# Graph convolution with residual and layer norm: relu and residuals of layer 2 in one VectorE operation, transposes between the last products

**Trace summary.** One profiled execution on the slowest core, in us unless ns is written; L12 is line 12 of the kernel. 1 busy time (PEld: TensorE's weight loads), 2 busy tenths in 40 slices (PEclk: granted clock), 3 DMA queues, 4 the chain that ended last, 5 costly groups with the idle time before them and its releaser, 6 DMA issues.

```text
span 810.1 us, 10600 instructions
## 1 busy us (share of the span) xinstructions
PE 796.1 (98%) x3736; PEld 668.4 (83%) x3736; DVE 413.1 (51%) x446; ACT 349.4 (43%) x360; POOL 8.8 (1%) x14
## 2 busy tenths in 40 slices
PE   6999999999999999999999999999999999999996
PEld 6988888888888888888888888888888888888885
DVE  5743445444445444454434546454554646455463
ACT  6644434444344443444444344343434434443441
POOL 0000000000000000000000000000000000000000
PEclk9999999999999999999999999999999999999998
DMA  8655565545565555654556566566666656666640
GB/s 279 225 188 205 184 208 205 188 170 189 198 214 192 171 185 202 209 201 162 204 197 237 205 227 227 186 234 218 233 230 230 225 192 231 215 236 224 236 154 26
DMA packets 47791, 164.92 MB, mean 204 GB/s; under 512 B 5536, under 2 KB 6688, under 8 KB 47776
## 3 DMA queue, kind: packets, MB, share of 16 engines
q1 hardware_dynamic: 47488, 164.45, 59.2%
q10 hardware_dynamic: 288, 0.26, 0.1%
HBM read 156.31 MB, written 8.39 MB: 203 GB/s over the span
## 4 chain that ended last, share of the span: by engine, by line
PE 97%; DMA 1%; DVE 1%; SPq 0%; ACT 0%; issue 0%; ACTq 0%
PE acc L579 30%; PE acc L580 30%; PE acc L578 30%; PE rows L578 2%; PE rows L579 2%; PE rows L580 2%; DMA raw<-x_t 1%; PE rows L636 1%; DVE stats L443 0%; DVE chunk_lo L392 0%; DVE y_lo L392 0%; ACT norm L312 0%; ACT chunk_hi L251 0%; SPq L167 0%; SPq L217 0%
## 5 line engine op out<-in xcount | busy, mean ns | idle before, releaser
L392 DVE TENSOR_TENSOR chunk_lo<-raw,chunk_hi 128x1024 fp32r<-128x1024 f32 (+1 forms) x265 | 322.7, 1220 | 370.9 <-ACT chunk_hi L251 365.7
L251 ACT ACTIVATE chunk_hi<-raw 128x1024 fp32r<-128x1024 f32 x263 | 278.9, 1060 | 419.3 <-PE acc L580 415.5
L578 PE MATMUL acc<-chunk_hi,z_hi 128*128 128x512 f32 (+1 forms) x520 | 201.2, 387 | 0.0
L580 PE MATMUL acc<-chunk_hi,z_lo 128*128 128x512 f32 (+1 forms) x520 | 200.7, 386 | 0.0
L579 PE MATMUL acc<-chunk_lo,z_hi 128*128 128x512 f32 (+1 forms) x520 | 200.6, 386 | 0.0
L578 PE MATMUL acc<-chunk_hi,y_hi 128*128 128x512 f32 x512 | 199.3, 389 | 0.0
L579 PE MATMUL acc<-chunk_lo,y_hi 128*128 128x512 f32 x512 | 199.3, 389 | 0.0
L580 PE MATMUL acc<-chunk_hi,y_lo 128*128 128x512 f32 x512 | 199.2, 389 | 0.0
L580 PEld LDWEIGHTS acc<-chunk_hi,z_lo 128*128 128x128 f32 x520 | 97.7, 188 | 19.6
L578 PEld LDWEIGHTS acc<-chunk_hi,z_hi 128*128 128x128 f32 x520 | 97.7, 188 | 19.6
L579 PEld LDWEIGHTS acc<-chunk_lo,z_hi 128*128 128x128 f32 x520 | 97.7, 188 | 19.3
(11 more groups left out here) (59 smaller groups left out, 335.2 us busy)
## 6 DMA issues: line engine op xcount, KB each, us to landing
raw<-adj_t SPq DMA_DIRECT2D x256, 512.0 KB, 3.4
feat_raw<-x_t SPq DMA_DIRECT2D x8, 512.0 KB, 4.2
h_t<-act_t SPq DMA_DIRECT2D x8, 512.0 KB, 4.9
feat_raw<-h_t SPq DMA_DIRECT2D x8, 512.0 KB, 5.6
res_h<-h_t SPq DMA_DIRECT2D x8, 512.0 KB, 4.1
res_x<-x_t SPq DMA_DIRECT2D x8, 512.0 KB, 5.5
raw<-x_t SPq DMA_DIRECT2D x7, 512.0 KB, 5.1
out<-norm SPq DMA_DIRECT2D x14, 256.0 KB, 2.1
```

Source lines behind the costliest of these rows:

```text
L251: nc.scalar.activation(chunk_hi[c % RING][:], raw[c % RING][:], ACT.Copy).then_inc(hi_ready, 1)
L392: return nc.vector.tensor_tensor(out=out_lo, in0=src, in1=hi.bitcast(F32), op=ALU.subtract)
L578: nc.tensor.matmul(dst, sh, mh, start=start, stop=False, skip_group_check=resumed)
L580: return nc.tensor.matmul(dst, sl, mh, start=False, stop=stop, skip_group_check=resumed)
```

**Old kernel.**

| what | value |
|---|---|
| median of 3 runs (lowest to highest) | 812.38 us (811.99 to 812.46) |
| profiled execution: its own time, its span | 811.94 us, 810.1 us |
| mean granted TensorE clock (share of full speed) | 0.997 |
| busy: PE, VectorE (DVE), ScalarE (ACT), GpSimd (POOL) | 98%, 51%, 43%, 1% |
| chain of work that ended last | PE 97%, DMA 1%, DVE 1% |
| DMA, mean over the span | 204 GB/s |

**Computes.**

```python
def _graph_conv(feats, adj, W, b):          # adj 4096x4096, feats 4096x256, W 512x256
    agg = adj @ feats
    cat = jnp.concatenate([feats, agg], axis=-1)
    return jax.nn.relu(jnp.einsum('nd,df->nf', cat, W) + b)
h = _graph_conv(x, adj, W1, b1)
out = jax.nn.relu(_graph_conv(h, adj, W2, b2) + h)
return layernorm(x + out)                   # over the 256 features, eps 1e-5, all float32
```

**Modification.** In layer 2 ScalarE no longer reads `acc`. VectorE reads it from PSUM, takes the maximum with -b2 and adds x + h + b2, which is the same as relu(z + b2) + x + h. For that it forms -b2 once and adds b2 into `res_h`, in two operations of half the width. This stands after VectorE's split of chunk 2 of the next block, where the sum stood after chunk 3; ScalarE's stood after its rounding of chunk 2. TensorE's first products of a block of layer 2 now wait for VectorE's operation. In the last block the order of TensorE, VectorE and ScalarE changes, and the mean and variance of its tiles come from `bn_aggr`.

```diff
 # ScalarE
-                    if layer == 1 and not first and c == EVAC_AT:
-                        evacuate(1, b - 1)
...
-            for piece in range(2):
-                evacuate_piece(piece)
-            for piece in range(2):
-                normalize_tile(piece)
+            act.wait_ge(shift_ready, LAST + 1)
+            normalize_tile(0)
+            normalize_tile(1)
+            store_tile(1)
+            act.wait_ge(shift_ready, LAST + 2)
+            normalize_tile(3)
+            store_tile(3)
...
 # VectorE
             def add_residuals(b):
                 dve.wait_ge(res_landed, 2 * 16 * (b + 1))
-                nc.vector.tensor_tensor(out=res_h[:], in0=res_h[:], in1=res_x[:],
-                                        op=ALU.add).then_inc(both_ready, 1)
+                for half in range(HALVES):
+                    nc.vector.scalar_tensor_tensor(out=res_h[:, half, :], in0=res_h[:, half, :],
+                                                   scalar=bias2[:, half:half + 1],
+                                                   in1=res_x[:, half, :], op0=ALU.add,
+                                                   op1=ALU.add).then_inc(both_ready, 1)
+
+            def residual(half, at=slice(0, BLOCK)):
+                return nc.vector.scalar_tensor_tensor(out=act_t[:, half, at], in0=acc[:, half, at],
+                                                      scalar=minus_bias2[:, half:half + 1],
+                                                      in1=res_h[:, half, at], op0=ALU.max, op1=ALU.add)
 
             def residuals(b):
-                dve.wait_ge(both_ready, b + 1)
+                dve.wait_ge(both_ready, HALVES * (b + 1))
                 for half in range(HALVES):
-                    dve.wait_ge(act_ready, HALVES * blocks_before(1, b) + half + 1)
-                    nc.vector.tensor_tensor(out=act_t[:, half, :], in0=act_t[:, half, :],
-                                            in1=res_h[:, half, :], op=ALU.add).then_inc(resid_ready, 1)
+                    if half == 0:
+                        dve.wait_ge(half_done, blocks_before(1, b) + 1)
+                    else:
+                        dve.wait_ge(chunk_used, chunks_before(1, b) + CHUNKS)
+                    residual(half).then_inc(resid_ready, 1)
...
 # stats_piece: six small operations on the sums of bn_stats become
+                for j in range(piece * PAIR, (piece + 1) * PAIR):
+                    nc.vector.bn_aggr(last_stats[:, j, :], stats[:, j, :]).then_inc(pair_ready, 1)
+                dve.wait_ge(pair_ready, 3 * LAST + PAIR * (piece + 1))
+                nc.vector.tensor_scalar(var_eps[:, at], last_stats[:, at, 1], EPS, None,
+                                        ALU.add).then_inc(eps_ready, 1)
...
-                    if layer == 1 and not first and c == EVAC_AT + 1:
+                    if layer == 1 and not first and c == EVAC_AT:
                         residuals(b - 1)
...
-            for piece in range(2):
-                residuals_piece(piece)
-            for piece in range(2):
-                stats_piece(piece)
-            for piece in range(2):
-                normalize_piece(piece)
+            residuals_piece(0)
+            stats_piece(0)
+            residuals_piece(1)
+            shift_piece(0)
+            stats_piece(1)
+            shift_piece(1)
+            normalize_tile(2)
...
 # TensorE, aggregate(layer, b, c), at c == 0
-                        pe.wait_ge(act_ready, HALVES * (blocks_before(layer, b) - 1) + half + 1)
+                        if layer == 0 or isinstance(b, int) and b == 0:
+                            pe.wait_ge(act_ready,
+                                       HALVES * (blocks_before(layer, b) - 1) + half + 1)
+                        else:
+                            pe.wait_ge(resid_ready, HALVES * (b - 1) + half + 1)
...
+            def finish():
+                for c in range(PIECE_AT, CHUNKS):
+                    pe.wait_ge(lo_ready, chunks_before(1, LAST) + c + 1)
+                aggregate_piece(0, 0)
+                aggregate_piece(0, 1)
+
+                pe.wait_ge(piece_ready, 1)
+                aggregate_piece(1, 0)
+                turn_piece(0)
+                aggregate_piece(1, 1)
+                turn_piece(1)
...
-            aggregate_pieces()
-            for piece in range(2):
-                turn_piece(piece)
+            finish()
```

More of the change, by code:

```diff
@@ L73, in graph_resnorm_kernel @@
         bias2 = sb("bias2", [P, HALVES])
+        minus_bias2 = sb("minus_bias2", [P, HALVES])
+        last_stats = sb("last_stats", [P, TILES, 2])
         identity = sb("identity", [P, P])
@@ L82, in graph_resnorm_kernel @@
         shift = sb("shift", [P, TILES])
-        sb("gap", [P, 32])
+        sb("gap", [P, 16])
         z_hi = sb("z_hi", [P, KT, D], F32R)
@@ L123, in graph_resnorm_kernel @@
         both_ready = sem("both_ready")
+        minus_bias_ready = sem("minus_bias_ready")
         piece_done = sem("piece_done")
-        piece_relu_ready = sem("piece_relu_ready")
         piece_ready = sem("piece_ready")
@@ L234, in _ @@
                 load_block(1, b)
-            for pair in range(2):
-                j = pair * PAIR
+            for j in (0, PAIR):
                 sp.wait_ge(tile_norm_ready[j], 1)
-                sp.dma_start(out[LAST, pair, :, 0, :],
-                             norm[pair][:, 0, :]).then_inc(out_stored[pair], 16)
+                sp.dma_start(out[LAST, j // PAIR, :, 0, :],
+                             norm[j // PAIR][:, 0, :]).then_inc(out_stored[j // PAIR], 16)
             for pair in range(2):
@@ L285, in self_high, with evacuate @@
                 feat_high(feat_raw[:], self_split(layer, b))
-            def evacuate(layer, b):
-                bias = (bias1, bias2)[layer]
+            def evacuate(b):
                 for half in range(HALVES):
                     if half == 0:
-                        act.wait_ge(half_done, blocks_before(layer, b) + 1)
+                        act.wait_ge(half_done, b + 1)
                     else:
-                        act.wait_ge(chunk_used, chunks_before(layer, b) + CHUNKS)
+                        act.wait_ge(chunk_used, chunks_before(0, b) + CHUNKS)
                     nc.scalar.activation(act_t[:, half, :], acc[:, half, :], ACT.Relu,
-                                         bias=bias[:, half:half + 1]).then_inc(act_ready, 1)
+                                         bias=bias1[:, half:half + 1]).then_inc(act_ready, 1)
             def h_high(b):
@@ L300, in h_high, with normalize_tile, store_tile @@
                 feat_high(act_t[:], h_split(b))
[L302 to L312, removed]
+            def normalize_tile(j):
+                pair = j // PAIR
+                nc.scalar.activation(norm[pair][:, j % PAIR, :], tail_tile(j), ACT.Identity,
                                      bias=shift[:, j:j + 1],
                                      scale=rstd[:, j:j + 1]).then_inc(tile_norm_ready[j], 1)
+            def store_tile(j):
                 act.wait_ge(tile_norm_ready[j], 1)
-                act.dma_start(out[LAST, piece, :, 1, :],
-                              norm[piece][:, 1, :]).then_inc(out_stored[piece], 16)
+                act.dma_start(out[LAST, j // PAIR, :, j % PAIR, :],
+                              norm[j // PAIR][:, j % PAIR, :]).then_inc(out_stored[j // PAIR], 16)
             def normalize(b):
@@ L337, in split_block @@
                     if of_h is not None and c == EVAC_AT:
-                        evacuate(0, of_h)
+                        evacuate(of_h)
                     if of_h is not None and c == EVAC_AT + 1:
@@ L356, in act_t_free @@
                     act.wait_ge(h_stored, 16 * b)
-                if layer == 1 and first:
-                    act.wait_ge(h_stored, 16 * BLOCKS)
                 if layer == 1 and not first:
-                    act.wait_ge(turned, 2 * b)
                     act.wait_ge(out_stored[1], 16 * b)
@@ L415, in feat_low, with minus_bias @@
                 low(feat_lo[:], src, feat_hi[:]).then_inc(feat_lo_ready, 1)
+            def minus_bias():
+                dve.wait_ge(const_landed, 48)
+                nc.vector.tensor_scalar(minus_bias2[:], bias2[:], -1.0, None,
+                                        ALU.mult).then_inc(minus_bias_ready, 1)
             def add_residuals(b):
                 dve.wait_ge(res_landed, 2 * 16 * (b + 1))
-                nc.vector.tensor_tensor(out=res_h[:], in0=res_h[:], in1=res_x[:],
-                                        op=ALU.add).then_inc(both_ready, 1)
+                for half in range(HALVES):
[3 more added lines that the diff above has]
+                                                   op1=ALU.add).then_inc(both_ready, 1)
@@ L430, in residuals_piece @@
             def residuals_piece(piece):
-                at = slice(piece * PIECE, (piece + 1) * PIECE)
-                dve.wait_ge(both_ready, LAST + 1)
```

(33 more changed lines are left out.)

**Estimate beforehand.** The prediction took TensorE to bound the kernel: 812.4 before, plus 4.2 for seven boundary stalls of 0.6, minus 1.2 at the end, gives 815.4 us, range 813.4 to 817.2.

**Outcome.** The edit hardly moved the run time (+0.46%).

| | before | changed |
|---|---|---|
| median of 6 runs each (lowest to highest) | 812.37 us (811.90 to 812.46) | 815.74 us (815.41 to 816.03) |
| profiled execution: its own time, its span | 811.94 us, 810.1 us | 815.86 us, 813.7 us |
| first 256-wide product of the last block begins | 796.21 | 800.91 |
| last store is issued | 807.78 | 811.27 |
| from that product to that issue | 11.57 us | 10.36 us |

The ratio is estimated at 1.0046, 95% interval 1.0036 to 1.0057: the kernel became slower, by 3.4 us in the medians. In the two profiled executions it lost 4.70 us up to the last pieces, won back 1.21 us behind them, and lost another 0.1 us after the last issue. Of the 4.70 us, 0.11 had come before layer 2 began.

A forecast was written before the change was run, and what follows sets the result against it.

The forecast's parts named there:

- TensorE bounds the kernel, so a stop at a boundary reaches the end in full: Layer 2: chain of waits 97% PE, matmuls without a gap, so whatever stops TensorE at a block boundary adds to the end.
- VectorE's operation sits behind its split of chunk 2, which cannot start earlier, and half 0 comes free too late: Layer 2 boundaries: split ends 754.31, half 0 is free at about 755.0; TensorE wants it at 754.51.
- A stall of 0.6 us, from 0.7 for the operation and 0.1 for signal and weight load: Seven layer 2 boundaries: TensorE starts about 0.5 late, 0.6 with semaphore and weight load; seven stalls add 4.2 us.
- Half 1 follows in time: Layer 2 boundaries: the accumulator's other half is emptied in time; no size was given.
- ScalarE's freed time is worth nothing: ScalarE, relieved of emptying the accumulator, gains nothing, as it idles on TensorE.
- The end gains 1.2 us: End of the kernel: with fewer small operations, the last store is issued 1.2 us sooner than 807.78.
- The early transposes: Kernel's end: the first pair's four transposes move ahead of the last product group, cost 0.55, push its end to 802.7.
- The last residuals: Kernel's end: queued behind the first pair's statistics, the last residual ends near 803.3.
- the last pair's statistics: Kernel's end: they start near 803.6 instead of 804.48.
- The other side, VectorE in time and 811.2 us: Rival: VectorE empties half 0 before TensorE wants it, no stalls, only the end's gain left, 811.2 us; chance of faster 0.08.

**Why the kernel became slower, as predicted.**

The main cause: at each of the seven block boundaries of layer 2 TensorE, which otherwise never pauses there, loses 0.64 us (0.73 at the last) because VectorE has not yet emptied half 0 of the accumulator. That is 4.6 us, and the new order at the end gives back 1.2 us. The kernel went from 812.37 to 815.74 us. With VectorE's operation moved one split earlier, and nothing else, the waits were gone and the kernel took 810.89 us beside 811.68 for the kernel before on the same chip.

- *TensorE bounds the kernel, so a stop at a boundary reaches the end in full.* Right. Blocks of layer 2 repeat every 47.14 us before and every 47.78 after the change; with the boundaries alone as changed the kernel took 4.56 us more than before.
- *VectorE's operation sits behind its split of chunk 2, which cannot start earlier, and half 0 comes free too late.* Right, and it is the place that does it, as the run with the operation one split earlier shows. The rounding of chunk 2 needs the buffer of chunk 14 of the old block, and then come ScalarE's 1.06 and VectorE's 1.23 us. VectorE works in the order of its program: its operation starts at 758.20, right behind the split, although the last product into half 0 had begun at 756.90, 1.3 us before. The Trainium skill states this in "PSUM — Partial Sum Buffer", section "Engine vs sequencer instructions": the queues of ScalarE and VectorE are strictly first in, first out; the trace agrees, with the operation at 758.20 and the split's record ending at 758.29. ScalarE, one step earlier in the same chain, had been done 0.47 us before TensorE needed the half.
- *A stall of 0.6 us, from 0.7 for the operation and 0.1 for signal and weight load.* Close, in part because errors offset one another. The base of the 0.7 was misread: 0.64 is half of a row that merges two operations whose records overlap, and a single plain sum took 0.68. The 0.1 had no row behind it. Measured, VectorE's operation takes 0.75 us, but starts 0.09 before the split's record ends, so half 0 is free 0.46 late and not 0.5. TensorE's first product then begins 0.51 late at six boundaries and 0.61 at the last. For the products behind a gap, which lose another 0.13 us at a boundary, the forecast had nothing. Six times 0.64 and 0.73 make 4.6 us, where 4.2 were forecast.
- *Half 1 follows in time.* Right: there are seven waits and not fourteen.
- *ScalarE's freed time is worth nothing.* Right. It lost 10 us of busy time (349 to 339) and waits for TensorE instead. With ScalarE emptying the accumulator again and the rest as changed, the kernel took the same 810.89 us as with VectorE one split earlier, so here it did not matter who emptied it, only when.
- *The end gains 1.2 us.* Right in size, 1.21 us in the trace, with steps that were off and offset one another. The early transposes push the end of the products by 0.43 us, not 0.58. The last residuals queue behind the first pair's statistics, as forecast, and end 6.98 us after the first 256-wide product, where the forecast came to 7.09. But the last pair's statistics have to wait for that pair's transposes and start 0.53 us after the last residual, not 0.3, and so 0.76 us earlier than before instead of 0.88; the operations behind them gain 0.45 and not 0.3. About half of the gain needs the transposes among the products: with them behind all products the end took 10.96 us, against 10.36 as changed and 11.57 before. In the median times the two kernels without boundary waits gained 0.8 us over before, with intervals (0.998 to 0.9999 of before) that hold 1.2 as well.
- *The other side, VectorE in time and 811.2 us.* This is what the kernel with the operation one split earlier did: its VectorE idled 1.76 us ahead of half 0, emptied it by 753.67, and TensorE went on at 754.08 as if nothing stood between.

**What to carry to other kernels.**

Ahead of moving an evacuation to another engine, look at what that engine runs just before it and when that work can start at the earliest: 0.41 us in hand or a loss of 0.64 us a block lay in one position of the queue, with the operation itself the same. An engine that is half idle on average (VectorE 51%) can still be busy at the one moment that counts. Where the releasing engine must stand ready, put the operation ahead of work that has slack, even if the engine then idles for it.

**What the runs showed of the hardware that was not expected.**

A `scalar_tensor_tensor` on VectorE costs the same from PSUM as from SBUF, and more than a plain `tensor_tensor`. By operation (ns of one, least, median and greatest; first and last start), first the changed kernel, whose first operand is the accumulator in PSUM, then the kernel in which ScalarE empties it and the first operand is `act_t` in SBUF, then the plain sum of before. The second operand is `res_h` in SBUF in all three:

```profile
L424 DVE SCALAR_TENSOR_TENSOR act_t<-acc,minus_bias,res_h x18: 474/743/747, 471.5 to 807.4; 128x512 f32<-128x512 f32 x14, 128x256 f32<-128x256 f32 x4
```

```profile
L446 DVE SCALAR_TENSOR_TENSOR act_t<-act_t,minus_bias,res_h x14: 744/746/747, 474.9 to 758.3; 128x512 f32<-128x512 f32 x14
```

```profile
L427 DVE TENSOR_TENSOR act_t<-act_t,res_h x14: 681/684/685, 474.7 to 758.1; 128x512 f32<-128x512 f32 x14
```

The first two are 0.74 to 0.75 us at 512 columns (the least of the first row, 474 ns, is one of its four of 256 columns); the plain sum of before took 0.684. So the 0.06 us above the plain sum belong to the operation, not to PSUM; the 0.7 that was forecast for it fell short by 0.04. The Trainium skill, "VectorE: DVE Perf Modes", section "The TRN2 errata", gives PSUM sources a fixed part that is 62 cycles (an estimate of about 0.065 us at the 0.96 GHz of its table) larger than that of SBUF sources; these runs do not show that difference for this operation, and the measurement decides.
